# One chunked stage for norms, feed-forwards and the state-space layer in a four-sublayer transformer block

### What is the reference?

```python
x = hidden                                     # (4, 1024, 128)
x = x + 0.5 * ffn(layernorm(x))                # "ffn0"
x = x + mamba(layernorm(x))                    # 256 channels, 16 states
x = x + 0.5 * ffn(layernorm(x))                # "ffn1", the same weights as ffn0
x = x + 0.5 * moe(layernorm(x))                # 8 experts, top 2: routing starts here
x = x + attention(rms_norm(x))
x = x + 0.5 * moe(layernorm(x))

def ffn(x):                                    # x_prev is x one token earlier
    r = sigmoid((mu_r * x + (1 - mu_r) * x_prev) @ W_r.T)
    k = (mu_k * x + (1 - mu_k) * x_prev) @ W_k.T
    return r * (square(relu(k)) @ W_v.T)

def mamba(x):
    x, z = split(x @ W_in.T)
    xc = g0 * silu(conv4(x) + b1) + g1 * silu(conv4_dilated(x) + b2)
    dt_low, B, C = split(xc @ W_x.T)
    delta = softplus(dt_low @ W_dt.T + b_dt)
    for t in tokens:                           # per channel and state
        h = h * exp(delta[t] * A) + delta[t] * B[t] * xc[t]
        y[t] = sum(h * C[t])
    return ((y + D * xc) * silu(z)) @ W_out.T
```

### Which lines change?

One phase takes the place of load, norms, feed-forwards and the state-space phase. It works by 8 chunks of 512 tokens. The tiles are now 128 x 512, 256 of them, and the scan of the second half of a sequence starts from a column that GpSimd saves after the first half. Beside the 32 tiles of chunk w run the convolution, projections and softplus of chunk w+1, the first norm and feed-forward and the second norm of chunk w+2, and the output projection, third norm, second feed-forward and fourth norm of chunk w-1. The token mix of the feed-forward is done by two matmuls with scaled weights in place of ScalarE and VectorE instructions; the sigmoid becomes a tanh, which takes its result untransposed. Part of softplus moves to ScalarE, and there are more buffers. The weights of experts and attention are requested behind the whole phase and are waited for by the expert phase and no longer by the routing.

```diff
+def macaron_phase(nc, g, A):
+    with Scope(nc, "mac") as s_:
+        DECAYS, STATES, READS, CSLOTS = 6, 4, 4, 4
+        AHEAD = 4
+        CHUNKS = B * HALVES
         PER = NB * NS
+        TILES = CHUNKS * PER
+        LAG = 2
...
+        fa = [s_.sb(f"fa{f}", [P, 1 + L]) for f in range(2)]
+        kact = [s_.sb(f"kact{f}", [P, CH]) for f in range(2)]
+        th = [s_.sb(f"th{f}", [P, 4, P]) for f in range(2)]
...
+        decay = s_.sb("decay", [P, DECAYS, CH])
+        state = s_.sb("state", [P, STATES, CH])
+        carry = s_.sb("carry", [P, NB, NS])
+        c_all = s_.sb("c_all", [P, CSLOTS, CH])
+        skip = s_.sb("skip", [P, 2, CH])
+        gated = s_.sb("gated", [P, 2, 4, P])
...
             def read_state(i):
+                q, blk, n = where(i)
                 pool.wait_ge(scanned, i + 1)
+                if q % HALVES == 0:
+                    pool.tensor_copy(carry[:, blk, n:n + 1], state[:, i % STATES, CH - 1:CH]).then_inc(carried, 1)
                 pool.wait_ge(c_in[i % CSLOTS], 16 * (i // CSLOTS + 1))
                 if i >= READS:
                     pool.wait_ge(summed, i - READS + 1)
                 pool.tensor_tensor(read[:, i % READS, :], state[:, i % STATES, :], c_all[:, i % CSLOTS, :], ALU.mult)\
                     .then_inc(read_ready, 1)
...
+                m, c = w + 1, w + 2
+                if m < CHUNKS:
+                    if t == 21:
+                        low_part(m, 0)
+                    if t == 24:
+                        low_part(m, 1)
                     if t == 26:
+                        make_delta(m, 0)
+                    if t == 27:
+                        make_u(m, 0)
+                    if t == 28:
+                        make_delta(m, 1)
+                    if t == 30:
+                        make_u(m, 1)
+                if c < CHUNKS and t == 31:
+                    rest(c)
...
+            def tanh(f, c):
+                act.wait_ge(r_ready[f], c + 1)
+                act.activation(th[f][:, :, :].rearrange("p j c -> p (j c)"), bank[:, BANK_FFN + f, :], ACT.Tanh,
+                               scale=0.5).then_inc(tanh_ready[f], 1)
...
+            def softplus_excess(m, blk):
+                k = 2 * m + blk
+                act.wait_ge(ex_ready, k + 1)
+                act.activation(low_bits[:, blk, :], ex[:, blk, :], ACT.Identity, bias=1.0).then_inc(one_more, 1)
+                act.wait_ge(one_more, k + 1)
+                act.activation(low_bits[:, blk, :], low_bits[:, blk, :], ACT.Identity, bias=1.0, scale=-1.0)\
+                    .then_inc(excess_ready, 1)
...
+            normalise(0, 2)
             for i in range(TILES):
+                q, blk, n = where(i)
+                w, t = divmod(i, PER)
+                p, m, c = w - 1, w + 1, w + 2
+                if i + AHEAD < TILES:
+                    decays(i + AHEAD)
+                if n == 8 and 2 * q + blk + 1 < 2 * CHUNKS:
+                    skip_term(2 * q + blk + 1)
+                if t == 2 and c < CHUNKS:
+                    copy_turned(0, c)
+                if t == 5 and m < CHUNKS:
+                    silu(m, 0, 0)
+                    silu_z(m, 0)
+                if t == 7 and p >= 0:
+                    copy_back(2 * p + 1, BANK_POST)
+                if t == 8 and c < CHUNKS:
+                    relu(0, c)
+                    square(0, c)
+                if t == 12:
+                    if m < CHUNKS:
+                        silu(m, 1, 0)
+                        silu_z(m, 1)
+                    if p >= 0:
+                        root(2, p)
+                if t == 15 and c < CHUNKS:
+                    tanh(0, c)
+                if t == 16 and p >= 0:
+                    normalise(2, p)
+                if t == 17 and m < CHUNKS:
+                    take_low(m)
+                if t == 18:
+                    if p >= 0:
+                        copy_turned(2, p)
+                    if m < CHUNKS:
+                        split_bc(m)
+                if t == 19 and m < CHUNKS:
+                    softplus_exp(m, 0)
+                if t == 20:
+                    if p >= 0:
+                        relu(1, p)
+                    if m < CHUNKS:
+                        softplus_excess(m, 0)
+                if t == 21:
+                    if p >= 0:
+                        square(1, p)
+                    if m < CHUNKS:
+                        split_bc_rest(m)
+                if t == 22:
+                    if p >= 0:
+                        tanh(1, p)
+                    if m < CHUNKS:
+                        softplus_exp(m, 1)
+                if t == 23 and m < CHUNKS:
+                    softplus_excess(m, 1)
+                if t == 24:
+                    if m < CHUNKS:
+                        softplus_ln(m, 0)
+                        softplus_ln(m, 1)
+                    if c < CHUNKS:
+                        root(1, c)
+                    if p >= 0:
+                        root(3, p)
+                if t == 25:
+                    copy_back(2 * w, BANK_Z)
+                if t == 27:
+                    if c < CHUNKS:
+                        normalise(1, c)
+                    if p >= 0:
+                        normalise(3, p)
                 if t == 29:
+                    if c < CHUNKS:
+                        copy_turned(1, c)
+                        split(c)
+                    if p >= 0:
+                        copy_turned(3, p)
+                if t == 30 and c + 1 < CHUNKS:
+                    normalise(0, c + 1)
...
+            def stats(k, c):
+                if k == 2:
+                    dve.wait_ge(added, c + 1)
+                else:
+                    dve.wait_ge(ffn_added[k // 2], c + 1)
+                for j in range(4):
+                    last = dve.bn_stats(out=stat[k][:, j, :], in_=g.x[:, 4 * c + j, :])
+                last.then_inc(stat_steps[k], 1)
+                dve.wait_ge(stat_steps[k], c + 1)
+                for j in range(4):
+                    last = dve.bn_aggr(out=mv[k][:, j, :], in_=stat[k][:, j, :])
+                last.then_inc(var_ready[k], 1)
+            def scale(k, c):
+                dve.wait_ge(std_ready[k], c + 1)
+                dve.wait_ge(staged[k], c)
+                dve.reciprocal(rstd[k][:, :], std[k][:, :]).then_inc(rstd_ready[k], 1)
+                dve.wait_ge(rstd_ready[k], c + 1)
+                dve.scalar_tensor_tensor(out=shift[k][:, :], in0=mv[k][:, :, 0], scalar=-1.0, in1=rstd[k][:, :],
+                                         op0=ALU.mult, op1=ALU.mult).then_inc(norm_ready[k], 1)
+            def ffn_add(f, c):
+                at = BANK_FFN + f
+                dve.wait_ge(tanh_ready[f], c + 1)
+                dve.wait_ge(v_ready[f], c + 1)
+                ps = bank[:, at, :]
+                dve.scalar_tensor_tensor(out=ps, in0=th[f][:, :, :].rearrange("p j c -> p (j c)"), scalar=1.0, in1=ps,
+                                         op0=ALU.add, op1=ALU.mult).then_inc(prod_ready[f], 1)
+                dve.wait_ge(prod_ready[f], c + 1)
+                x = g.x[:, 4 * c:4 * c + 4, :].rearrange("p j c -> p (j c)")
+                dve.scalar_tensor_tensor(out=x, in0=ps, scalar=0.25, in1=x, op0=ALU.mult, op1=ALU.add)\
+                    .then_inc(ffn_added[f], 1)
...
             def drive(i):
+                q, blk, n = where(i)
+                if n == 0:
+                    dve.wait_ge(u_ready, 2 * q + blk + 1)
                 dve.wait_ge(b_spread, i + 1)
+                dve.tensor_tensor(bank[:, BANK_DRIVE + i % 2, :], u[:, q % 2, blk, :], bank[:, BANK_DRIVE + i % 2, :],
+                                  ALU.mult).then_inc(driven, 1)
             def scan(i):
+                q, blk, n = where(i)
                 dve.wait_ge(decay_ready, i + 1)
                 dve.wait_ge(driven, i + 1)
                 if i >= STATES:
                     dve.wait_ge(read_ready, i - STATES + 1)
+                initial = 0.0
+                if q % HALVES == 1:
+                    dve.wait_ge(carried, PER * (q // HALVES) + NS * blk + n + 1)
+                    initial = carry[:, blk, n:n + 1]
+                dve.tensor_tensor_scan(state[:, i % STATES, :], decay[:, i % DECAYS, :],
+                                       bank[:, BANK_DRIVE + i % 2, :], initial, ALU.mult, ALU.add).then_inc(scanned, 1)
...
             for i in range(TILES):
                 drive(i)
                 scan(i)
+                w, t = divmod(i, PER)
+                p, m, c = w - 1, w + 1, w + 2
+                if t == 3 and p >= 0:
+                    gate_z(2 * p + 1)
+                if t == 8 and m < CHUNKS:
+                    gate_mix(m, 0, 0)
+                if t == 10 and p >= 0:
+                    add_x(p)
+                    stats(2, p)
+                if t == 14:
+                    if m < CHUNKS:
+                        gate_mix(m, 1, 0)
+                if t == 15 and p >= 0:
+                    scale(2, p)
```

(231 more changed lines are left out.)

890 lines of the change are left out of this document (399 added, 491 removed).

### Where does the old version spend its time?

How to read it: one execution, slowest core, us unless ns; L and a number is a source line. 1 busy time by engine, 2 the same in 40 slices (tenths; PEclk the granted TensorE clock), 3 DMA queues, 4 the chain that set the end, 5 groups by cost and what they waited for, 6 DMA issues and landing times. The chain is left out here.

```text
span 2172.2 us, 37551 instructions
## 1 busy us (share of the span) xinstructions
PE 1668.8 (77%) x10858; PEld 1387.6 (64%) x10859; DVE 1379.5 (64%) x2725; ACT 1017.4 (47%) x2013; POOL 767.7 (35%) x563
## 2 busy tenths in 40 slices
PE   4648767687667664788629999999999999729883
PEld 2416445364455433677628899898999989628772
DVE  4638878788689766433265676767767676573334
ACT  4577568667543262455423343334334343315551
POOL 0115775775776301677610010001001000047773
PEclk9879779789676785799958999999999999859997
DMA  2003323333234131111120000000000000101115
GB/s 74 0 31 116 114 100 117 108 112 121 91 129 144 64 126 39 34 49 47 45 68 1 0 0 0 0 0 0 0 0 0 0 0 0 39 6 48 48 47 132
DMA packets 64515, 111.55 MB, mean 51 GB/s; under 512 B 9434, under 2 KB 42654, under 8 KB 63936
## 3 DMA queue, kind: packets, MB, share of 16 engines
q1 hardware_dynamic: 53568, 91.00, 12.7%
q0 software_dynamic: 9216, 17.85, 3.0%
q10 hardware_dynamic: 1664, 1.89, 0.3%
HBM read 95.76 MB, written 15.99 MB: 51 GB/s over the span
## 5 line engine op out<-in xcount | busy, mean ns | idle before, releaser
L576 POOL TENSOR_TENSOR taps_in<-mamba_state,mamba_c_all 128x1024 f32<-128x1024 f32 x128 | 304.4, 2378 | 182.6 <-DVE mamba_state L783 141.7
L1797 ACT ACTIVATE attn_probs<-attn_ps_s,attn_neg_max 128x128 f32<-128x128 f32 (+7 forms) x258 | 190.8, 740 | 367.3 <-DVE attn_neg_max L1835 283.2
L1720 PE MATMUL attn_ps_o<-attn_v,attn_pT 128*128 x2304 | 303.3, 277 | 2.3 <-issue 1.4
L783 DVE TENSOR_TENSOR_SCAN mamba_state<-mamba_decay,mamba_bank 128x1024 f32<-128x1024 f32 x128 | 292.6, 2286 | 11.5
L1720 PEld LDWEIGHTS attn_ps_o<-attn_v,attn_pT 128*128 128x128 f32 x2304 | 277.6, 192 | 7.9 <-issue 5.8
L1694 PE MATMUL attn_ps_s<-attn_xk,attn_y 128*128 (+1 forms) x1158 | 268.0, 358 | 1.1 <-ACT attn_probs L1797 1.1
L1835 DVE TENSOR_REDUCE attn_neg_max<-attn_ps_s 128x1 f32<-128x128 f32 (+7 forms) x258 | 194.1, 752 | 75.2 <-PE attn_ps_s L1696 73.3
L678 ACT ACTIVATE mamba_decay<-mamba_delta,neg_a 128x1024 f32<-128x1024 f32 x128 | 146.5, 1149 | 142.5 <-DVE mamba_state L783 141.7
L1466 ACT ACTIVATE experts_hT<-experts_ps_h,experts_b 128x128 f32<-128x128 f32 x576 | 164.6, 369 | 103.3 <-PE experts_ps_h L1433 103.1
L937 PEld LDWEIGHTS mamba_bank<-ident,taps_in 128*128 128x128 f32 x1024 | 143.5, 168 | 107.7 <-POOL taps_in L576 90.8
L1694 PEld LDWEIGHTS attn_ps_s<-attn_xk,attn_y 128*128 128x128 f32 x1158 | 195.4, 191 | 26.4 <-issue 1.3
(11 more groups left out here) (236 smaller groups left out, 2745.9 us busy)
## 6 DMA issues: line engine op xcount, KB each, us to landing
mamba_c_all<-c_rows SPq DMA_DIRECT2D x128, 512.0 KB, 3.7
combine_rows<-expert_rows SPq DMA_DIRECT2D x32, 256.0 KB, 4.9
w<-in_w SPq DMA_DIRECT2D x2, 2048.0 KB, 9.8
token_rows<-ln_stage SPq DMA_DIRECT2D x16, 256.0 KB, 2.7
experts_xs<-token_rows,source POOLq DMA_INDIRECT x144, 2.5
expert_rows<-experts_ys,target POOLq DMA_INDIRECT x144, 2.3
x<-in_hidden SPq DMA_DIRECT2D x4, 512.0 KB, 9.1
out_x<-x SPq DMA_DIRECT2D x8, 256.0 KB, 4.2
```

The costliest lines, as they stand in the source:

```text
L576: pool.tensor_tensor(read[:, i % READS, :], state[:, i % STATES, :], c_all[:, i % CSLOTS, :], ALU.mult)\
L783: dve.tensor_tensor_scan(state[:, i % STATES, :], decay[:, i % DECAYS, :], flat(pair(i)), 0.0, ALU.mult, ALU.add).then_inc(scanned, 1)
L1720: last = pe.matmul(ps_o[:, 0:D], pT[:, s % 2, j * P:(j + 1) * P], v[:, G % 2, j, (s // TB) * D:(s // TB + 1) * D], start=(j == 0), stop=(j ...
L1797: act.activation(probs[:, s % 2, 0:n], ps_s[:, s % 2, 0:n], ACT.Exp, bias=neg_max[:, s % 2:s % 2 + 1], accum_out=row_sum[:, s % 4:s % 4 + ...
```

### What were the times without the change?

| | |
|---|---|
| time, median of 3 runs | 2174.1 us (2171.67 to 2174.78) |
| the profiled execution | 2173.97 us, span 2172.2 us |
| busy share of the span | TensorE 77%, weight load 64%, VectorE 64%, ScalarE 47%, GpSimd 35% |
| mean granted TensorE clock | 0.869 of full speed |
| 0 to 175 us, VectorE busy | 88.95 us |
| 175 to 740 us, VectorE busy | 460.59 us |
| 740 to 860 us, VectorE busy | 70.27 us |

### Did it help?

The kernel now needs 2.2% less time.

The changed kernel takes 2126.4 us (median of 4 runs, 2123.87 to 2128.19) against 2174.4 us before: ratio 0.978, 95% interval 0.9763 to 0.9797. The profiled execution has a span of 2126.5 us.

A forecast was written before the change was run, and what follows sets the result against it. The prediction took VectorE to set the pace of the tiles, with all engines nearly full. From 2174 us, 117 us go at the two ends and 73 us come back in the tiles: 2130 us, range 2075 to 2185.

The forecast's parts named there:

- The start: Ahead of the first product only one chunk's work stands: 95 to 100 us in place of 157.8, about 60 us go.
- The end: Behind the last scan, one chunk's output projection, norm, feed-forward and norm: serial chain of about 35 us, about 57 us go.
- Product and scan of 256 tiles: In the tiles, 512 columns cost about 0.68 + 1.2 us each on VectorE: some 490 us, 40 us over before.
- VectorE's work besides product and scan: In the tiles, a dozen 512-column instructions and norms' statistics add about 14 us a chunk; VectorE's floor is some 590 us.
- Waits: In the tiles, nearly full engines and bursts of six convolution matmuls add about 7 us a chunk, making 650 us.
- The sum: Whole kernel: 117 us off the two ends, 73 us more in the tiles, 2174 - 117 + 73 = 2130 us.
- The way to the other side: Tiles keep the earlier ratio, 461 of 565 us: 590 us become 723 us, time about 2203 us; slower had chance 0.18.

### Why was the prediction right, and which of its steps were not?

In both kernels the middle of the changed part is a run of tiles: for each, a matmul of TensorE spreads B over the partitions (the spread), and VectorE then multiplies (product) and scans. The main cause of the measured 48 us: work of the two ends moved under the tiles, and one chunk of 512 tokens in place of a sequence of 1024 is what remains exposed. Ahead of the first product 80.9 us stand in place of 157.8, behind the last scan 36.7 in place of 92.7, together 133 us less; the tiles took 87.3 us of them back, since VectorE, which sets their pace, was busy 575.3 us there in place of 472.1. That VectorE's work is what counts shows in two runs that took the same 47 us of work off TensorE in the tiles: where VectorE lost 41 us with it (second feed-forward and its two norms put back behind the tiles) the tiles shrank by 44 us, and where VectorE kept its work (two thirds of the convolution's matmuls left out) by 16 us.

How the gain is shared: with both overlaps undone, so that only the second norm and the state-space layer stayed in chunks, the kernel took 2152.8 us, 20.5 us under the kernel before: 39.6 us less ahead of the tiles, 28.9 us more in them, 5.1 us less from there to the routing, and 3.8 us less behind the routing, where both kernels do the same work. That run also keeps the rest of the change (softplus partly on ScalarE, more buffers, later requests for weights), and no run separates these from the smaller chunk. The two overlaps bring the other 26.4 us. They are not alike. With only the second feed-forward and its two norms put back behind the tiles the time was 2130.3 us: the end was 50.7 us longer, but the tiles 44.2 us shorter, so this overlap is worth about 4 us, little more than the 2.7 us by which the untouched part behind the routing differed between the two profiles. It costs much because it holds much VectorE work: two sets of norm statistics and scalings and one residual update a chunk, 41 us. With only the first norm and feed-forward put back ahead the time was 2141.6 us: the start was 37.2 us longer and the tiles 21.3 us shorter, VectorE's part being 10 us, because most of this overlap runs on TensorE (27.5 us in the tiles) and ScalarE (20.8 us).

Step by step:

- The start, forecast at 95 to 100 us, measured 80.9. The step was too high by about 17 us.
- The end, forecast as a chain of 35 us, measured 36.7. Right.
- Product and scan of 256 tiles, forecast at some 490 us, measured 494.4 by summed durations. The size is right, the sum behind it was not: 256 times the 1.88 us forecast for a tile are 481 us, and a tile measured 1.93, since the scans took 1.22 and 1.28 us and not 1.2. Cutting the tiles in two in the kernel before, and nothing else, cost 28.7 us, so the smaller tile is a loss by itself; the gain comes from what it leaves exposed.
- VectorE's work besides product and scan, forecast at 14 us a chunk, measured 101.9 / 8 = 12.7 us. Right within the estimate. The forecast's 490 + 8 x 14 would be 602 us and not the 590 that it goes on with; with 481, 112 and 8 x 7 us of waits the terms give 649, so its 650 holds.
- Waits, the step that failed, forecast at 7 us a chunk on top of a floor of 590 us of VectorE work. The tiles took 663.9 us, 14 us more than the 650 forecast. That hides half of the miss: VectorE was busy 575.3 us, as its records overlap by 21 us, and idle 88.6 us, 11 us a chunk. Of these 57.3 us are the wait for the spread and 25.3 us short gaps ahead of the scans, which the forecast did not name. The reason failed too. The forecast blamed engines nearly full and bursts of six convolution matmuls. With two thirds of the convolution's matmuls left out, the tiles shrank by only 16 us, and the wait for the spread went from 57.3 to 45.8 us. With a single delta projection (one of the matmuls that prepare the next chunk) issued one tile later and all matmuls kept, the tiles shrank by 36.6 us and that wait to 23.1 us. So most of that wait (34.2 of 57.3 us) went with a change in the order of TensorE's queue alone: a matmul that had to wait for VectorE's step in the same tile stood ahead of the next spread. It came seven times and cost VectorE 29.3 us in all, longer than the standstill itself (3.7 us at most) because TensorE then worked off what stood ahead of the spread, and all seven times did so at a granted clock of 0.50. How much of the 34.2 us is the standing still and how much the clock behind it was not separated.
- The sum, 2130 us against 2126.4, is closer than its terms: the start was 17 us better and the tiles 14 us worse, and the two misses nearly cancel. That it came so close is luck.
- The way to the other side, tiles that keep the ratio of VectorE work to stretch of before and so a slower kernel, did not happen: VectorE was busy 575.3 of 663.9 us (0.87) in place of 472.1 of 576.6 (0.82). The forecast named only the wait for the spread in the tiles of before; VectorE's waits for ScalarE were 59.4 us there, and 2.1 us after. They were gone as well with both overlaps undone (1.6 us); which part of the chunked form removed them was not tried.

What was not tried: the order of TensorE's queue was changed at one place only, and what makes the remaining 23.1 us of waits for the spread is open but for one wait of 4.1 us: there a convolution matmul ahead of the spread waits 3.5 us for ScalarE. The two overlaps are worth 26.4 us together but 19.1 us (3.9 + 15.2) one at a time. The difference stands in the waits of the tiles: undone together they took 50.5 us off VectorE's busy time there, undone one at a time 41.1 + 10.0, but off its idle time 7.9 us against 3.1 + 11.2. What makes this difference is open.

### What carries over to other kernels?

Price overlapped work by what it takes of the engine that sets the pace in the stretch it moves to, not by its length where it stood: here an end that was 51 us shorter paid 44 us in the tiles. When engines run through fixed orders, look in the timeline for an instruction that waits for the pacing engine while work for that engine stands behind it; moving it by one tile was worth 35 us, about three quarters of what the whole rewrite gained. A wait for a busy-looking engine is not proof of load: take load away and see whether the wait goes.

### What did the runs show of the hardware?

A tiny VectorE instruction can last as long as GpSimd's. The norm's shift (L824, 4 columns) took 0.16 us in three of its four places outside the tiles and 0.32 us in the fourth; in the tiles it took 0.16 to 1.27 us, on average 0.84 us. The reciprocal just ahead of it, as small but with a single input, took 0.155 us on average there. The timeline of after shows one such place:

```profile
706.53 1.27 POOL L459 TENSOR_TENSOR taps_in<-mac_state,mac_c_all 128x512 f32<-128x512 f32 x1 [0.69 <-DVE mac_state L876]
706.55 1.26 DVE L824 SCALAR_TENSOR_TENSOR mac_shift<-mac_mv,mac_rstd 128x4 f32<-128x4 f32 x1
```

GpSimd's product started 0.02 us earlier, and both ended at 707.8. The 20 such instructions in the tiles took 16.7 us, where 0.16 us each would be 3.2. The Trainium skill, page "SBUF — State Buffer", section "Who interferes with whom", states that a VectorE instruction with two SBUF inputs contends with a GpSimd instruction that reads SBUF, and that the one that comes second is blocked until the first has finished. This trace agrees: L824 reads two SBUF operands, and it ended with GpSimd's instruction. No run here moved it away to see what it gives back.

A scan of 512 columns took 1.28 us with its start value from a column in SBUF and 1.22 us with the constant zero, in the changed kernel and in the kernel before with its tiles cut in two alike; over 128 scans that is 7.7 us.

Behind each of the seven standstills of TensorE at the delta projection, 3.4 to 3.7 us long, the granted clock was 0.50, the lower of its two levels (1.2 in place of 2.4 GHz). The two matmuls of the projection took 2.04 us there; issued one tile later they took 1.09 us in one of these places, at a granted clock of 1.00.
